# Holding the last block's items a second time, and ordering tiles so that a round of a pairwise kernel uses each array tile once

**Trace summary.** One profiled execution on the slowest core, in us unless ns is written; L12 is line 12 of the kernel. 1 busy time (PEld: TensorE's weight loads), 2 busy tenths in 40 slices (PEclk: granted clock), 3 DMA queues, 4 the chain that ended last, 5 costly groups with the idle time before them and its releaser, 6 DMA issues.

```text
span 203.1 us, 5793 instructions
## 1 busy us (share of the span) xinstructions
PE 190.1 (94%) x2536; PEld 64.1 (32%) x2536; DVE 138.3 (68%) x146; ACT 17.5 (9%) x28; POOL 95.6 (47%) x104
## 2 busy tenths in 40 slices
PE   0699999989999999999999999999989999999893
PEld 0243342232233232342243332423333332322341
DVE  0387966218888889968877988678886758762500
ACT  2001010110001110020020201102000100000513
POOL 3777777777777777777777777200000000000000
PEclk9999999999999999999999999999999999999999
DMA  4999992001000000100000000000000000000000
GB/s 92 361 333 390 388 359 65 13 16 17 14 17 13 16 16 16 16 13 16 16 13 16 16 16 17 9 5 0 3 3 3 0 3 3 0 3 0 0 0 4
DMA packets 8304, 11.69 MB, mean 58 GB/s; under 512 B 3140, under 2 KB 5576, under 8 KB 8280
## 3 DMA queue, kind: packets, MB, share of 16 engines
q1 hardware_dynamic: 5080, 9.68, 13.9%
q0 software_dynamic: 3200, 1.64, 4.4%
HBM read 11.31 MB, written 0.00 MB: 56 GB/s over the span
## 4 chain that ended last, share of the span: by engine, by line
PE 91%; issue 2%; DMA 2%; DVE 2%; ACT 1%; SPq 1%; DVEq 0%
PE u_ps L570 33%; PE z_ps L594 22%; PE u_ps L494 13%; PE misc_ps L606 7%; PE u_ps L656 3%; PE u_ps L606 3%; PE misc_ps L553 3%; DMA tables_sb<-in_short_tables 2%; PE misc_ps L539 2%; PE u_ps L505 2%; DVE hidden_sb L459 1%; PE misc_ps L546 1%; DVE product_sb L451 1%; ACT hidden_sb L401 0%; ACT z_sb L375 0%
## 5 line engine op out<-in xcount | busy, mean ns | idle before, releaser
L451 DVE TENSOR_TENSOR product_sb<-u_ps,factor_sb 128x1024 f32<-128x1024 f32 x93 | 109.1, 1219 | 30.7 <-PE u_ps L570 30.7
L320 POOL DMA_INDIRECT rows_sb<-in_tbl,ids_sb x100 | 95.4, 954 | 32.8 <-issue 30.2
L570 PE MATMUL u_ps<-factor_sb,w_sb 32*32 32x512 f32 x1488 | 74.2, 597 | 0.2 <-DVE product_sb L451 0.2
L594 PE MATMUL z_ps<-product_sb,constants_sb 128*32 128x512 f32 x372 | 50.1, 604 | 0.1
L570 PEld LDWEIGHTS u_ps<-factor_sb,w_sb 32*32 32x32 f32 x1488 | 23.8, 103 | 31.8 <-issue 18.7
L494 PE MATMUL u_ps<-product_sb,tables_sb 128*128 128x512 f32 x56 | 27.1, 636 | 6.7 <-DMA tables_sb<-in_short_tables 6.7
L594 PEld LDWEIGHTS z_ps<-product_sb,constants_sb 128*32 128x32 f32 x372 | 7.5, 108 | 39.4 <-DVE product_sb L451 24.6
L606 PE MATMUL misc_ps<-z_sb,w_sb 128*32 128x256 f32 x256 | 18.9, 380 | 0.3 <-DVE hidden_sb L459 0.3
L494 PEld LDWEIGHTS u_ps<-product_sb,tables_sb 128*128 128x128 f32 x56 | 10.9, 202 | 22.2 <-issue 14.1
L433 DVE SCALAR_TENSOR_TENSOR masked_sb<-id_bytes,codes_sb,u_ps 128x512 f32<-128x512 uint8 x14 | 10.5, 748 | 10.7 <-PE u_ps L494 10.4
L418 DVE TENSOR_SCALAR product_sb<-id_bytes,codes_sb 128x512 f32<-128x512 uint8 x28 | 12.7, 500 | 4.7 <-DMA id_bytes<-in_short_ids 4.7
(11 more groups left out here) (21 smaller groups left out, 23.6 us busy)
## 6 DMA issues: line engine op xcount, KB each, us to landing
rows_sb<-in_tbl,ids_sb POOLq DMA_INDIRECT x100, 2.3
id_bytes<-in_short_ids SPq DMA_DIRECT2D x4, 384.0 KB, 6.4
w_sb<-in_w_blocks SPq DMA_DIRECT2D x2, 768.0 KB, 10.7
w_sb<-in_w SPq DMA_DIRECT2D x1, 1536.0 KB, 17.3
tables_sb<-in_short_tables SPq DMA_DIRECT2D x2, 480.0 KB, 7.7
w_sb<-in_w_blocks SPq DMA_DIRECT2D x1, 960.0 KB, 13.5
tables_sb<-in_short_tables SPq DMA_DIRECT2D x2, 384.0 KB, 6.1
w_sb<-in_w_blocks SPq DMA_DIRECT2D x1, 512.0 KB, 8.3
```

The lines of the kernel that those rows point to most:

```text
L320: pool.indirect_dma_start(rows_sb[:, j // QUAD - GATHERED_BLOCK, t, j % QUAD, :], None, tables[j], bass.IndirectOffsetOnAxis(ap=ids_sb[:, ...
L451: dve.tensor_tensor(product_sb[:, k % PRODUCT_SLOTS, :, :], u_ps[:, bank:bank + 2, :], factor, ALU.mult).then_inc(multiplied, 1)
L570: last = nc.tensor.matmul(u_ps[quadrant(q), s % U_BANKS, :], w_sb[rows, W_PLACES[s][q], q, :], factor_sb[rows, j // QUAD, :], start=True, ...
L594: last = nc.tensor.matmul(z_ps[quadrant(group), :], summing_sb[:, DIM - row:2 * DIM - row], product_sb[:, (s // 2) % PRODUCT_SLOTS, s % 2, :],
```

**Old kernel.**

| what | value |
|---|---|
| time, median of 3 runs | 204.39 us (203.83 to 204.85) |
| the profiled execution: time | 204.87 us |
| the profiled execution: span of the trace | 203.1 us |
| granted TensorE clock | 1.00 of full speed |
| TensorE matmuls busy | 190.1 us, 94% of the span |
| VectorE busy | 138.3 us, 68% |
| GpSimd busy | 95.6 us, 47% |
| share of the chain that ended last: TensorE | 91% |
| contractions (L570) in that chain | 33% |
| sums (L594) in that chain | 22% |

**Task.**

```python
e = jnp.stack([tbl_f[ids[:, f]] for f in range(39)], axis=1)   # (512, 39, 32), written out in the original
p = e[:, ROW, :]                                               # all 741 pairs i < j
q = e[:, COL, :]
z = jnp.einsum('bpc,apc,bpa->bp', p, w, q)                     # w: (32, 741, 32)
h = jnp.concatenate([z, dense_ctx], axis=1)
h = jnp.maximum(h @ W_top1 + b_top1, 0.0)                      # 757 -> 512
h = jnp.maximum(h @ W_top2 + b_top2, 0.0)                      # 512 -> 256
y = h @ W_top3                                                 # 256 -> 1
```

**Patch.** The three items of block 9 get a second place in row group 3: item 36 in the free quarter of block 9 (by the turn itself, which now fills all four quarters), items 37 and 38 in two added blocks of `factor_sb`, copied there by two DMAs once the last block has been lifted out of PSUM. The planner searches for four tiles that use each of the 16 array tiles once, taking either place of a copied item; tiles that fit no such round stay pending over the following stages, and what is left at the end is put in rounds as far as it goes. A round's contraction is now one step with one wait on the multiplications, and waits on loads, lifts and layer-one inputs that an earlier round has already passed are left out. The memset of block 9's free quarter and its wait go.

```diff
--- before.py
+++ after.py
@@ -1,5 +1,6 @@
 import numpy as np
 from contextlib import ExitStack
+from itertools import product
 
 import concourse.bass as bass
 import concourse.mybir as mybir
@@ -15,7 +16,6 @@
 BATCH_TILES = BATCH // LANES
 BLOCKS = -(-ITEMS // QUAD)
 LAST_BLOCK = BLOCKS - 1
-LAST_ITEMS = ITEMS - QUAD * LAST_BLOCK
 WINDOW = 2 * DIM + QUAD
 CONSTANTS = LANES + DIM + WINDOW
 M1 = HIDDEN1 // LANES
@@ -25,6 +25,19 @@
 def pair_index(i, j):
 
     return i * (2 * ITEMS - i - 1) // 2 + j - i - 1
+
+
+COPIED = range(QUAD * LAST_BLOCK, ITEMS)
+SLOTS = {(j, j % QUAD): j for j in range(ITEMS)}
+SLOTS.update({(j, QUAD - 1): QUAD * (LAST_BLOCK + 1 + k) - 1 for k, j in enumerate(COPIED)})
+FACTOR_BLOCKS = BLOCKS + len(COPIED) - 1
+ITEM_AT = {slot: j for (j, _), slot in SLOTS.items()}
+
+
+def lane_choices(j):
+
+
+    return [lane for lane in range(QUAD) if (j, lane) in SLOTS]
 
 
 def plan_tiles():
@@ -59,22 +72,53 @@
                 spare = next(p[t] for p in partners if t < len(p))
                 tiles.append((b, [p[t] if u else spare for p, u in zip(partners, used)], used))
 
-    def clashes(tile, others):
-        return sum(tile[1][q] % QUAD == other[1][q] % QUAD for other in others for q in range(QUAD))
-
-    ordered = []
+    def lanes(chosen):
+
+        ways = [next((way for way in product(*[lane_choices(tile[1][q]) for tile in chosen])
+                      if len(set(way)) == len(way)), None) for q in range(QUAD)]
+        return None if None in ways else ways
+
+    def fill(chosen, pending):
+        if len(chosen) == QUAD:
+            return chosen
+        for at, tile in enumerate(pending):
+            if lanes(chosen + [tile]):
+                found = fill(chosen + [tile], pending[at + 1:])
+                if found:
+                    return found
+        return None
+
+    ordered, pending = [], []
     for tiles in stages:
-        while tiles:
-            tile = min(tiles, key=lambda t: clashes(t, ordered[len(ordered) - len(ordered) % QUAD:]))
-            tiles.remove(tile)
-            ordered.append(tile)
-
-    return [t for k in range(0, len(ordered), 2) for t in sorted(ordered[k:k + 2], key=lambda t: t[0])]
+        pending += tiles
+        chosen = fill([], pending)
+        while chosen:
+            ordered.append(chosen)
+            for tile in chosen:
+                pending.remove(tile)
+            chosen = fill([], pending)
+    while pending:
+        chosen = [pending.pop(0)]
+        for tile in list(pending):
+            if len(chosen) < QUAD and lanes(chosen + [tile]):
+                pending.remove(tile)
+                chosen.append(tile)
+        chosen += [pending.pop(0) for _ in range(min(QUAD - len(chosen), len(pending)))]
+        ordered.append(chosen)
+
+    placed = []
+    for chosen in ordered:
+        ways = lanes(chosen) or [[lane_choices(tile[1][q])[0] for tile in chosen] for q in range(QUAD)]
+        seated = [(block, [SLOTS[j, ways[q][t]] for q, j in enumerate(partners)], used)
+                  for t, (block, partners, used) in enumerate(chosen)]
+        for k in range(0, len(seated), 2):
+            placed += sorted(seated[k:k + 2], key=lambda tile: tile[0])
+    return placed
 
 
 TILES = plan_tiles()
 N_TILES = len(TILES)
-PAIRS = [(s, q, QUAD * block + q, partners[q]) for s, (block, partners, used) in enumerate(TILES)
+PAIRS = [(s, q, QUAD * block + q, ITEM_AT[partners[q]]) for s, (block, partners, used) in enumerate(TILES)
          for q in range(QUAD) if used[q]]
 assert sorted(tuple(sorted((i, j))) for _, _, i, j in PAIRS) == [
     (i, j) for i in range(ITEMS) for j in range(i + 1, ITEMS)]
@@ -97,13 +141,15 @@
     depth = {(r, q): 0 for r in range(QUAD) for q in range(QUAD)}
     places = []
     for _, partners, _ in TILES:
-        places.append([depth[j % QUAD, q] for q, j in enumerate(partners)])
-        for q, j in enumerate(partners):
-            depth[j % QUAD, q] += 1
+        places.append([depth[slot % QUAD, q] for q, slot in enumerate(partners)])
+        for q, slot in enumerate(partners):
+            depth[slot % QUAD, q] += 1
     return places, max(depth.values())
 
 
 W_PLACES, W_DEPTH = plan_weights()
+NEEDED_BLOCK = [max(min(max(partners) // QUAD, LAST_BLOCK), block) for block, partners, _ in TILES]
+NEEDS_COPY = [max(partners) // QUAD > LAST_BLOCK for _, partners, _ in TILES]
 W_BOUNDS = [0, 4, 12, 24, 36, W_DEPTH]
 
 
@@ -154,7 +200,7 @@
 TURN_LEAD = 2
 TURN_ROUND = {}
 for _n in range(LOOKED_UP_BLOCKS, BLOCKS):
-    _first = min(s for s, (b, partners, _) in enumerate(TILES) if b == _n or any(j // QUAD == _n for j in partners))
+    _first = NEEDED_BLOCK.index(_n)
     TURN_ROUND[max(0, _first // QUAD - TURN_LEAD)] = _n
 assert len(TURN_ROUND) == BLOCKS - LOOKED_UP_BLOCKS
 
@@ -234,7 +280,7 @@
 
         rows_sb = sbuf("rows_sb", [LANES, BLOCKS - GATHERED_BLOCK, BATCH_TILES, QUAD, DIM])
 
-        factor_sb = sbuf("factor_sb", [LANES, BLOCKS, BATCH])
+        factor_sb = sbuf("factor_sb", [LANES, FACTOR_BLOCKS, BATCH])
         w_sb = sbuf("w_sb", [LANES, W_DEPTH, QUAD, DIM])
         product_sb = sbuf("product_sb", [LANES, PRODUCT_SLOTS, 2, BATCH])
 
@@ -278,7 +324,7 @@
         multiplied = sem("multiplied")
         summed = sem("summed")
         z_kept = sem("z_kept")
-        last_block_cleared = sem("last_block_cleared")
+        copied = sem("copied")
         visit_made = sem("visit_made")
         early_kept = sem("early_kept")
         late_added = sem("late_added")
@@ -356,6 +402,11 @@
             sp.dma_start(b2_sb[:], b2).then_inc(tail_loaded, 16)
             sp.dma_start(dense_sb[:], dense_t).then_inc(tail_loaded, 16)
             sp.dma_start(placing_sb[:], placing).then_inc(tail_loaded, 16)
+            sp.wait_ge(lifted, BLOCKS)
+            for j in COPIED[1:]:
+                slot = SLOTS[j, QUAD - 1]
+                sp.dma_start(factor_sb[quadrant(QUAD - 1), slot // QUAD, :], factor_sb[quadrant(j % QUAD), LAST_BLOCK, :]
+                             ).then_inc(copied, 16)
             sp.wait_ge(y_kept, 1)
             for q in range(QUAD):
                 sp.dma_start(out[:, LANES * q:LANES * (q + 1)], y_sb[DIM * q:DIM * q + 1, :]).then_inc(stored, 16)
@@ -365,9 +416,8 @@
         def _(act):
             def lift(n):
 
-                used = DIM * (QUAD if n < LAST_BLOCK else LAST_ITEMS)
                 act.wait_ge(turned, n + 1)
-                act.activation(factor_sb[0:used, n, :], misc_ps[0:used, :], ACT.Copy).then_inc(lifted, 1)
+                act.activation(factor_sb[:, n, :], misc_ps[:], ACT.Copy).then_inc(lifted, 1)
 
             def keep_z(c):
 
@@ -405,8 +455,6 @@
 
         @block.vector
         def _(dve):
-            dve.memset(factor_sb[DIM * LAST_ITEMS:LANES, LAST_BLOCK, :], 0.0).then_inc(last_block_cleared, 1)
-
             def make_one_hots(j):
 
                 dve.wait_ge(bytes_loaded[GROUP_OF[j]], 16)
@@ -443,8 +491,6 @@
 
                 dve.wait_ge(u_made, k + 1)
                 dve.wait_ge(lifted, max(low, high) + 1)
-                if high == LAST_BLOCK:
-                    dve.wait_ge(last_block_cleared, 1)
                 if k >= PRODUCT_SLOTS:
                     dve.wait_ge(summed, (k - PRODUCT_SLOTS) // 2 + 1)
                 bank = 2 * (k % U_UNITS)
@@ -547,30 +593,39 @@
                                                 masked_sb[0:lanes, FOUND_INDEX["tall", n] % MASKED_SLOTS, :],
                                                 start=False, stop=True, tile_position=(0, DIM * q))
                 for t in range(BATCH_TILES):
-                    for j in items:
+                    for q in range(QUAD):
+                        j = ITEM_AT[QUAD * n + q]
                         if j >= LOOKED_UP:
-                            q = j % QUAD
                             last = nc.tensor.matmul(misc_ps[quadrant(q), LANES * t:LANES * (t + 1)],
-                                                    rows_sb[:, n - GATHERED_BLOCK, t, q, :], identity_sb,
+                                                    rows_sb[:, n - GATHERED_BLOCK, t, j % QUAD, :], identity_sb,
                                                     start=True, stop=True, tile_position=(0, DIM * q))
                 last.then_inc(turned, 1)
 
-            def contract(k):
-
-                if k >= U_UNITS:
-                    pe.wait_ge(multiplied, k - U_UNITS + 1)
+            def contract(r):
+
+                units = range(2 * r, min(2 * r + 2, UNITS))
+                if units[-1] >= U_UNITS:
+                    pe.wait_ge(multiplied, units[-1] - U_UNITS + 1)
                 else:
                     pe.wait_ge(masked, len(FOUND))
-                for s in (2 * k, 2 * k + 1):
-                    block_of, partners, _ = TILES[s]
-                    pe.wait_ge(w_loaded[w_chunk(s)], 16)
-                    pe.wait_ge(lifted, max(j // QUAD for j in partners) + 1)
-                    for q, j in enumerate(partners):
-                        rows = quadrant(j % QUAD)
```

(37 more changed lines are left out.)

**Forecast.** TensorE was taken to bound the pair stage. 9.0 - 1.7 - 1.5 - 1.0 - 1.0 = 3.8 us, plus about 0.7 us, gave a forecast of 199.9 us, range 197.2 to 202.3 us.

**After the run.** Run time went down by 3.5%.

The kernel after takes 197.67 us (median, 197.25 to 197.78) against 204.39 us, a ratio of 0.9652 with a 95% interval of 0.9619 to 0.9685: 6.7 us faster, 2.2 us below the predicted 199.9 us and inside the range. The profiled execution took 197.78 us with a span of 195.9 us.

What follows compares the result with a forecast made beforehand.

Steps and rivals of the forecast that it cites:

- Clashes cleared: Pair stage on TensorE: about fourteen clashing rounds of 47, once cleared, were to give about 9 us.
- Clashing rounds left: Pair stage: two or three clashing rounds were to remain after the new order, giving 1.7 us back.
- The single wait: Early rounds without a layer-one piece: cannot fall much below 2.4 us, against about 2.3 us; some 1.5 us lost over a dozen.
- The gather of block 8: Block 8's turn, moved from round 29 to 26, awaits its last gather, landing near 116 us; roughly 1 us lost.
- The copies: Two DMA copies start after the last lift, needed about a round later: a stall of about 1 us.
- The final two tiles: End of the pair stage: the final two tiles, fully clashing before the change, were to give about 0.7 us.

**Why the prediction was right, and which of its terms were not.**

**The main cause.** The kernel became 6.7 us faster because rounds whose tiles clash in the array are gone. With the new order and the copies but every wait as before, the kernel took 198.53 us against 204.99 us: 6.5 us. Before, fifteen full rounds clashed (the prediction counted about fourteen), at 1.83 to 2.23 us a contraction where a clean one took about 1.26 us; after, one does, at 1.90 us. Three kernels with the same new waits show the same step by step, counting the half-filled last round: 16 clashing rounds took 203.06 us, 11 took 201.48 us, one took 197.67 us. The Trainium skill, "TensorEngine Tiling (Array Packing)", section "Key Properties", says that different tiles of the array can load weights and multiply in parallel. The trace agrees: a round's 32 records of 0.60 us each end within 1.09 us when each array tile is used once, and take 1.90 us when they clash. The prediction named this cause, and it holds. The number of clashes in a round mattered little here: by the kernel's plan, the round of this line of the chain before has a single clash, and it took as long as rounds with four (1.85 us):

```profile
128.07 1.83 PE u_ps L570 x32
```

**More than half of the order's gain needs the second places.** Block 9's three items lie in three row groups, and a clean round needs all four. With the planner kept to the first places, rounds 36 to 45 clashed at 1.85 us and more, and the kernel took 201.48 us in place of 197.67 us. With the same waits and the old order it took 203.06 us, so the second places bring 3.8 of 5.4 us.

**Clashes cleared: 9.0 us, mostly paid.** The prediction worked this out from about fourteen clashing rounds and the durations of their contractions. With the order alone the contractions' busy time fell by 8.4 us (74.2 to 65.8 us), but 6.5 us reached the end. Part of the loss can be read: TensorE's waits for additions of VectorE grew from 1.0 to 2.1 us. The fall itself was held down in early rounds without a layer-one piece: VectorE's multiplications follow one another there at 1.16 us, 2.31 us a round, and a kernel with shorter contractions, the new order with a multiplication wait for each unit of two tiles, keeps to the same 2.31 us. The rest of the loss stays open.

**Clashing rounds left: two or three, 1.7 us back.** Only one was left, 0.8 us (1.90 less 1.09 us). The planner's search placed the odd tiles better than the prediction took it to.

**The single wait: 1.5 us lost.** Right in mechanism, and near in size, in part by luck. Giving each unit of two tiles its own multiplication wait again brought the kernel from 197.67 to 196.09 us, 1.6 us. With one wait a round, the next contraction starts only after a multiplication, and that unit's next multiplication only after the contraction: 1.17 + 1.24 us and small change, 2.48 us a round where it was 2.3 us. That is 0.17 us a round (2.48 less 2.31 us), more than the 0.1 us of the prediction (2.4 against 2.3 us); the total came out near because the kernel without the joined wait spends 0.7 us waiting for a gather. So joining the two waits, one part of the change, worked against the rest.

**The gather of block 8: 1.0 us lost.** This step failed. The new order moves the turn of block 8 three rounds forward, and the prediction let it wait for the block's last gather. It stood at 116.33 us in the changed kernel and waited for no gather, since the single wait had already slowed the early rounds; with a wait per unit the turn did wait, 0.7 us, and the chain ran back along the gathers. The two losses were added up, but they lie one behind the other: whichever comes first hides the other.

**The copies: a stall of about 1 us.** The first contraction that needed them sat idle for 0.8 us. The prediction gave no row for the size of this term; the copying DMAs took 2.36 us, and most of that was covered by other work.

**The final two tiles: 0.7 us.** Their contraction went from 1.84 to 1.02 us, 0.8 us.

**Missing from the sum: the waits taken out.** The change also leaves out waits on loads and lifts that earlier rounds have already passed. The prediction gave them no term, and TensorE shows no idle time for them. They lengthen the issue of a round's weight loads, from 0.25 to 0.42 us, and the contraction with it, from 1.09 to about 1.26 us. Put back at every tile, with one multiplication wait a round, they made the kernel 202.70 us, 5.0 us slower. With a multiplication wait for each unit of two tiles the same waits, with the layer-one waits repeated too, cost less, 2.4 us (198.53 against 196.09 us): early rounds without a piece take 2.31 us there with them or without them, as VectorE sets their pace. With the old order, the new waits as a whole brought 1.9 us (204.99 to 203.06 us). With the new order they brought 0.9 us (198.53 to 197.67 us), and the intervals of their ratios to the kernel before overlap: here the joined multiplication wait takes back 1.6 us of the 2.4 us that the removed waits bring.

**Missing too: a wait that came up behind the gain.** Three times a layer-one piece waits until VectorE has added the partial result before it out of the same PSUM bank, 2.8 us in all, where before it was 0.3 us at pieces and 0.7 us at a turn. VectorE's addition stands behind a multiplication that starts about when the round's contraction ends, and TensorE meanwhile does only the sums. Each of the three waits follows a clean contraction. Where a clashing contraction stands in that place, it covers most of the wait: with the second places not used, two such pieces waited 0.3 us together. With the new order and the old waits, where clean contractions take 1.25 us and more, the three waits came to 2.1 us. So the length of the contraction goes with the wait; no run changed it alone.

So the sum of 4.5 us was low by 2.2 us: fewer clashing rounds left (0.9 us), the gather not paid (1.0 us) and the removed waits are on one side, the new waits for additions and the part of the cleared clashes that VectorE hid on the other. These terms are not independent, and the runs settle only the ones named with a time of a kernel.

**What to carry to other kernels.**

Count the array tiles that a round uses: when matmuls on small tiles run side by side, one clash can lengthen the whole round as much as four do (here from about 1.26 to 1.83 us), and a second copy of the few operands that break the pattern can be cheap. Take out waits that an earlier wait already covers even where the engine shows no idle time, but don't join two waits into a later one that closes a loop between two engines. Before adding up several losses, ask whether they lie one behind the other: a delay upstream can pay for the wait downstream.

**What was not expected of the hardware.**

Waits that had long been met were not free on TensorE: eight more a round took the round's weight loads from 0.25 to 0.42 us. And a full row of VectorE can hide a wait. In the timeline of the kernel after,

```profile
71.21 11.11 DVE L497 TENSOR_TENSOR product_sb<-u_ps,factor_sb 128x1024 f32<-128x1024 f32 x9
```

shows nine multiplications without a gap, at 1.23 us each, while the chain shows every second one released by a contraction; where nothing holds them back they follow at 1.16 us, each record of 1.22 us overlapping the next. The pitch tells it, the busy share does not.
